# A four-batch transformer with experts: the last dense pass in two staggered halves, and the last attention's output product and norms moved ahead

**Profile.** How to read it: one execution, slowest core, us unless ns; L and a number is a source line. 1 busy time by engine, 2 the same in 40 slices (tenths; PEclk the granted TensorE clock), 3 DMA queues, 4 the chain that set the end, 5 groups by cost and what they waited for, 6 DMA issues and landing times. The chain is left out here.

```text
span 1198.0 us, 12343 instructions
## 1 busy us (share of the span) xinstructions
PE 825.7 (69%) x4364; PEld 463.9 (39%) x4364; DVE 692.4 (58%) x1392; ACT 365.8 (31%) x571; POOL 416.4 (35%) x507
## 2 busy tenths in 40 slices
PE   5266855988889788797978879677773358507820
PEld 2132323453346434443564444236332136305610
DVE  6393034797664789676558885744525842503426
ACT  2004820206822230483304128620310211203412
POOL 1002500206723136375211636721163112263743
PEclk9697986999999899898989999889886669658975
DMA  2793123000013101001120000020610000007875
GB/s 70 253 302 116 45 87 84 1 3 20 36 56 95 57 21 68 15 35 47 60 76 18 25 9 28 36 66 18 249 36 0 1 0 1 20 15 218 190 192 192
DMA packets 75686, 85.70 MB, mean 72 GB/s; under 512 B 15301, under 2 KB 60352, under 8 KB 75620
## 3 DMA queue, kind: packets, MB, share of 16 engines
q1 hardware_dynamic: 66568, 76.98, 20.2%
q0 software_dynamic: 8192, 6.74, 3.0%
q10 hardware_dynamic: 864, 1.18, 0.3%
HBM read 43.10 MB, written 42.92 MB: 72 GB/s over the span
## 5 line engine op out<-in xcount | busy, mean ns | idle before, releaser
L1086 DVE TENSOR_REDUCE negmax<-psum 128x2 f32<-128x256 f32 (+3 forms) x256 | 193.4, 816 | 27.7 <-PE psum L687 26.1
L955 POOL TENSOR_SCALAR_AFFINE_SELECT probs<-probs 128x256 f32<-128x256 f32 x256 | 143.1, 584 | 170.2 <-ACT probs L841 167.8
L841 ACT ACTIVATE probs<-psum 128x1024 f32<-128x1024 f32 x128 | 125.0, 1038 | 218.6 <-PE psum L698 217.9
L685 PE MATMUL psum<-kst,qst 128*128 128x128 bf16 (+3 forms) x512 | 119.1, 305 | 61.9 <-DMA qst<-probs 36.4
L938 POOL TENSOR_TENSOR rsB<-veB,mhalf 128x4 f32<-128x4 f32 (+1 forms) x32 | 27.4, 856 | 244.8 <-DVE veB L457 244.8
L971 POOL DMA_INDIRECT slots_d<-routed,idx x96 | 93.9, 978 | 47.6 <-issue 27.7
L718 PE MATMUL psum<-probs,vaug 128*32 128x512 f32 (+3 forms) x1024 | 86.5, 482 | 26.6 <-POOL probs L955 19.3
L687 PE MATMUL psum<-causal,identb 128*128 128x128 bf16 x512 | 99.3, 222 | 0.0
L685 PEld LDWEIGHTS psum<-kst,qst 128*128 128x128 bf16 x512 | 50.3, 99 | 123.6 <-issue 55.0
L698 PE MATMUL psum<-qst,kst 128*128 128x512 bf16 (+2 forms) x384 | 75.2, 327 | 23.8 <-ACT probs L841 14.9
L963 POOL TENSOR_TENSOR big<-big,z 128x512 f32<-128x512 f32 (+1 forms) x24 | 30.6, 1276 | 109.4 <-ACT z L827 70.4
(11 more groups left out here) (236 smaller groups left out, 1407.2 us busy)
## 6 DMA issues: line engine op xcount, KB each, us to landing
heads_d<-hout SPq DMA_DIRECT2D x32, 256.0 KB, 2.0
probs<-in_we SPq DMA_DIRECT2D x20, 384.0 KB, 6.5
acc_d<-x SPq DMA_DIRECT2D x3, 2176.0 KB, 17.1
qst<-probs SPq DMA_DIRECT2D x42, 128.0 KB
probs<-acc_d SPq DMA_DIRECT2D x7, 512.0 KB, 7.7
slots_d<-x SPq DMA_DIRECT2D x1, 3468.0 KB, 17.8
big<-slots_d SPq DMA_DIRECT2D x32, 96.4 KB, 5.2
kst<-probs SPq DMA_DIRECT2D x42, 64.0 KB
```

The source lines that it names most:

```text
L685: pe.matmul(psum[:, to, 0:(i + 1) * P], qst[:, j, i * P:(i + 1) * P], kst[:, par, j // 2, 0:(i + 1) * P], start=True, stop=True)
L841: act.activation(probs[:, at + par, 0:OWN], pflat[:, 1024 * par:1024 * par + OWN], ACT.Exp, scale=SCALE).then_inc(*sc_exp.up(1))
L955: pool.affine_select(out=blocks, in_=blocks, compare_op=ALU.is_ge, fill=0.0, base=0, pattern=[[0, 2], [1, P]], channel_multiplier=-1).then ...
L1086: dve.tensor_reduce(negmax[:, i, 2 * j:2 * j + 2], psum[:, to:to + 2, 0:(i + 1) * P], AX.X, ALU.max, negate=True).then_inc(*mx_rd.up(1))
```

**Starting point.**

- measured time, median of 3 runs: 1203.15 us (1201.09 to 1208.41)
- the profiled execution, its own time: 1199.77 us
- its span: 1198.0 us
- mean granted clock of TensorE over the span: 0.864
- PE busy: 825.7 us (69%)
- DVE busy: 692.4 us (58%)
- POOL busy: 416.4 us (35%)
- ACT busy: 365.8 us (31%)

**Task.**

```python
x = x + LN(attention(LN(x)))                       # 32 heads of 8, causal
x = x + LN(ffn(LN(x)))                             # silu(g) * u, 256 -> 704 -> 256
# RWKV: h = LN(LN(x)), xk, xv, xr = mixtures of h with h one token back
k, v = xk @ Wk.T, xv @ Wv.T
def step(carry, kv_t):
    aa, bb, pp = carry
    kt, vt = kv_t
    ww = time_first + kt
    p = jnp.maximum(pp, ww)
    e1 = jnp.exp(pp - p)
    e2 = jnp.exp(ww - p)
    out = (e1 * aa + e2 * vt) / (e1 * bb + e2)
    ww2 = pp + decay
    p2 = jnp.maximum(ww2, kt)
    e1b = jnp.exp(ww2 - p2)
    e2b = jnp.exp(kt - p2)
    return ((e1b * aa + e2b * vt, e1b * bb + e2b, p2), out)
sr = jax.nn.sigmoid(jnp.einsum('btc,dc->btd', xr, Wr))
x = x + jnp.einsum('btd,cd->btc', rwkv, Wo)        # rwkv = sr * out
kf = jnp.square(jax.nn.relu(jnp.einsum('btc,fc->btf', xk2, Wck)))
kv = jnp.einsum('btf,cf->btc', kf, Wcv)
x = x + jax.nn.sigmoid(jnp.einsum('btc,dc->btd', xr2, Wcr)) * kv
# experts: scores = sqrt(softplus(h @ gate_w.T)), the 6 largest of 32,
# at most 96 tokens for an expert in the order of the tokens
pos = jnp.cumsum(onehot, axis=0) - 1
valid = pos < CAP
```

**Change tried.** Two things are changed. In the iteration with the last attention (`ahead`), the output product of attention goes ahead of the receptance product `F_CR` on TensorE, and on VectorE its norm, the sum into `x2` and the next norm (now written to `hA`) go ahead of `mixing_out`. The sixth and seventh iteration are replaced by `finish()`: the last batch's dense stage in two halves of 256 tokens, the second some steps behind the first, with all eight PSUM banks in turn (two half products share a bank), the last product of the gate on VectorE instead of GpSimd, and the routing of the last batch in two parts of 12 indirect DMAs each. `before_of(k)` gives each part its own rows of `before`, whose size grows by one.

```diff
+            ahead = attend == B - 1
...
+                    if ahead:
+                        attention_out()
+                    if doB:
                         pe.wait_ge(*B_xs.to(5))
                         tokens(F_CR, wkv[5], wcr, NC)
...
+                    if doA and not ahead:
                         if not doB:
                             pe.wait_ge(later, 16 * N_LATER)
                         if doP:
                             pe.wait_ge(*A_qk.to(2))
-                        for j in range(NT):
-                            for k in range(NC):
-                                ins = pe.matmul(psum[:, j // 2, (j % 2) * C:(j % 2 + 1) * C], attT[:, k, j * P:(j + 1) * P],
-                                                wo0[:, k, :], start=(k == 0), stop=(k == NC - 1))
-                        ins.then_inc(*A_wo.up(1))
+                        attention_out()
...
+                    if ahead:
+                        deviations(A_var, 1, A_rs, veA, rsA)
+                        deviations(B_var, 5, B_rs, veB, rsB)
                     for i in range(4 if doB else 0):
-                        deviations(B_var, 5 + i, B_rs, veB, rsB, slice(i // 2 * 2, i // 2 * 2 + 2))
-                    if doA:
+                        deviations(B_var, 5 + ahead + i, B_rs, veB, rsB, slice(i // 2 * 2, i // 2 * 2 + 2))
+                    if doA and not ahead:
...
+                    if doB and not ahead:
                         mixing_out()
...
+                    if ahead:
+                        norm(hA, x2).then_inc(*A_next.up(1))
+                        mixing_out()
                     if shared:
                         shared_hidden()
                     if doB:
                         logits()
-                    if doA:
+                    if doA and not ahead:
                         norm(hB, x2).then_inc(*A_next.up(1))
...
+        def finish():
+
+
+            H = T // 2
+            b = B - 1
+            NG, CKS = 2 * NI, NF // 2
+            th = [r2[:, i // 2, H * (i % 2):H * (i % 2 + 1)] for i in range(4)]
+            FULL, PART = NT * TOPK, NT * TOPK // 2
+
+            order = [("T1", 0), ("T1", 1)] + [("GU", g) for g in range(8)] + [("RK", 0), ("DOWN", 0)]
+            order += [("GU", g) for g in range(8, NG)] + [("T2", 0), ("DOWN", 1), ("K", 0), ("V", 0), ("R", 0)]
+            order += [("T2", 1), ("K", 1), ("V", 1), ("R", 1), ("WO", 0), ("T3", 0)] + [("CK", q) for q in range(CKS)]
+            order += [("CR", 0), ("WO", 1), ("CV", 0), ("T3", 1)] + [("CK", q) for q in range(CKS, 2 * CKS)]
+            order += [("CR", 1), ("CV", 1), ("T4", 0), ("LG", 0), ("RK", 1), ("T4", 1), ("LG", 1)]
+            order += [("S", 0), ("S", 1), ("RK", 2), ("SD", 0), ("SD", 1)]
+            number = {name: n for n, name in enumerate(order)}
+            done = dict(number)
...
+            tiles_in = ((0, NT), (0, 2), (2, NT))
...
+                def fill(*name):
+
+                    n = number[name]
+                    if n >= 8:
+                        by, count = read_off[order[n - 8]]
+                        pe.wait_ge(*by.to(count))
+                    elif n >= 6:
+                        pe.wait_ge(*B_lg.to(0))
+                        pe.wait_ge(*B_sh.to(0))
+                    return fbank(*name)
...
+                def gate_up(g):
+
+                    h, m = divmod(g, NI)
+                    n = P if m < NI - 1 else ILAST
+                    to = fill("GU", g)
+                    for up, w in enumerate((wgate, wup)):
+                        for k in range(NC):
+                            ins = pe.matmul(to[0:n, H * up:H * up + H], w[:, k, m * P:m * P + n], hT[:, k, cols(h)],
+                                            start=(k == 0), stop=(k == NC - 1))
+                    ins.then_inc(*B_mm.up(1))
...
+                def channel_values(h, j):
+                    if j == 0:
+                        pe.wait_ge(*B_kf.to(CKS * (h + 1)))
+                    tokens("CV", h, big, wcv, NF, tiles=range(j, j + 1))
...
+                transposed("T1", 0, hA, A_next.to(0))
+                transposed("T1", 1, hA, A_next.to(0))
+                pe.wait_ge(*B_hT.to(1))
+                for g in range(NI):
+                    gate_up(g)
+                pe.wait_ge(*B_hT.to(2))
+                for g in range(NI, 8):
+                    gate_up(g)
+                ranks(0)
+                down(0)
+                for g in range(8, NG):
+                    gate_up(g)
+                transposed("T2", 0, hB, B_h.to(1))
+                down(1)
+                mixed(0)
+                transposed("T2", 1, hB, B_h.to(2))
+                mixed(1)
+                time_out(0)
+                transposed("T3", 0, hB, B_h.to(3))
+                channel_keys(0)
+                channel_receptance(0)
+                time_out(1)
+                channel_values(0, 0)
+                transposed("T3", 1, hB, B_h.to(4))
+                channel_values(0, 1)
+                channel_keys(1)
+                channel_receptance(1)
+                channel_values(1, 0)
+                transposed("T4", 0, routed, B_h.to(5))
+                channel_values(1, 1)
+                logits(0)
+                ranks(1)
+                transposed("T4", 1, routed, B_h.to(6))
+                logits(1)
+                shared_gate_up(0)
+                shared_gate_up(1)
+                ranks(2)
+                shared_down(0)
+                shared_down(1)
...
+                pool.wait_ge(*C_idx.to(1))
+                put_rows(0, 2)
+                dev(1, 0)
+                put_rows(2, 3)
+                dev(2, 0)
+                dev(3, 0, True)
+                put_rows(3, 8)
+                dev(4, 1)
+                put_rows(8, 9)
+                dev(5, 1)
+                dev(6, 1, True)
+                put_rows(9, 10)
+                values(0)
+                put_rows(10, 17)
+                dev(7, 0)
+                put_rows(17, 20)
+                values(1)
+                put_rows(20, FULL)
+                squares(0, 1, 2, 3)
+                dev(8, 1)
+                dev(9, 0)
+                squares(4, 5)
+                dev(10, 0)
+                squares(6, 7)
+                dev(11, 1)
+                dev(12, 1)
+                for k in (1, 2):
+                    pool.wait_ge(*C_idx.to(k + 1))
+                    put_rows(PART * (k - 1), PART * k)
+                pool.wait_ge(*C_put.to(16 * 2 * FULL))
...
+                def hidden(g):
+
+                    h, m = divmod(g, NI)
+                    n = P if m < NI - 1 else ILAST
+                    at = big[0:n, m, cols(h)]
+                    dve.wait_ge(*B_gate.to(g + 1))
+                    dve.scalar_tensor_tensor(at, at, gus[0:n, m:m + 1], fbank("GU", g)[0:n, H:T], ALU.mult, ALU.mult)\
+                        .then_inc(*B_hid.up(1))
...
+                def time_quotient(h):
+
+                    w0, w2, w3, k_, v_ = (wkv[i][:, :, cols(h)] for i in (0, 2, 3, 4, 5))
+                    at = H * h
+                    dve.wait_ge(*B_ex.to(4 * h + 4))
+                    dve.tensor_tensor(w0, w3, aa[:, :, at:at + H], ALU.mult)
+                    link(dve.tensor_tensor(k_, w3, bb[:, :, at:at + H], ALU.mult))
+                    dve.wait_ge(*B_ev.to(h + 1))
+                    dve.tensor_tensor(w0, w0, v_, ALU.add)
+                    link(dve.tensor_tensor(k_, k_, w2, ALU.add))
+                    link(dve.reciprocal(k_, k_))
+                    dve.wait_ge(*B_rt.to(h + 1))
+                    rt = flat(hB[:])[:, T * h:T * h + T].rearrange("p (k t) -> p k t", t=H)
+                    link(dve.scalar_tensor_tensor(k_, rt, 1.0, k_, ALU.add, ALU.mult))
+                    dve.scalar_tensor_tensor(w0, w0, 0.5, k_, ALU.mult, ALU.mult).then_inc(*B_rwkv.up(1))
...
+                def mixing_out(h):
+
+                    if h == 0:
+                        dve.wait_ge(*C_put.to(16 * FULL))
+                        link(dve.tensor_copy(routed[:, :, C], tok[:]))
+                    dve.wait_ge(*B_crt.to(h + 1))
+                    dve.wait_ge(*B_mm.to(made("CV", h)))
+                    dve.scalar_tensor_tensor(two(hB, h), two(hB, h), 1.0, tokens_of("CV", h), ALU.add, ALU.mult)\
+                        .then_inc(*B_cv.up(1))
+                    dve.wait_ge(*B_cv.to(h + 1))
+                    link(dve.scalar_tensor_tensor(two(z, h), two(hB, h), 0.5, two(z, h), ALU.mult, ALU.add))
+                    seen_var["out", h] = variances(z, h)
...
+                dve.wait_ge(*B_lg.to(0))
+                route_start(0)
+                gate(0)
+                route_root(0)
+                gate(1)
+                hidden(0)
+                gate(2)
+                hidden(1)
+                route_choose(0)
+                for g in range(3, 8):
+                    gate(g)
+                    hidden(g - 1)
+                route_slots(0)
+                swiglu_out(0)
+                gate(8)
```

(68 more changed lines are left out.)

417 lines of the change are left out of this document (416 added, 1 removed).

**Effect.** New time over old: 0.9658, so faster.

| | before | after |
|---|---|---|
| measured time, median | 1202.24 us (4 runs) | 1161.43 us (4 runs, 1158.82 to 1162.89) |
| ratio after to before, 95% interval | | 0.9658 (0.9632 to 0.9684) |
| the profiled execution: own time, span | 1199.77, 1198.0 us | 1160.95, 1159.2 us |
| PE busy | 825.7 us | 819.2 us |
| DVE busy | 692.4 us | 708.9 us |

The account below looks back on a forecast made before the run. The prediction took a dependency chain in the last dense pass, not any engine, to bound the time up to the experts. Scatters ending 47 us earlier, less 4 us allowance, gave 1203 - 47 + 4 = 1160 us, range 1147 to 1180.

Parts of the forecast that it names:

- the early scatters: Last batch's routing on POOL: twelve of 24 scatters, 1.28 us each, leave early and end near 1007.
- The sum: Whole kernel: 1203 - 47 + 4 = 1160 us; chance of being faster 0.95.
- the last scatter: End of POOL's scatters before the experts: near 1024 instead of 1071.8, put as 47 us earlier.
- VectorE's work in the pass: Last dense pass: half-size operations, the gate's last product and a third routing raise DVE's work from 93.8 to 112 us.
- The constant parts: After the last scatter: the experts' 116.8 us stay; the next stage had begun 9.4 us after the scatters.
- The first twelve scatters: On POOL: they can leave behind the last norm's power, near 992.
- The moved attention product as zero: Before the last pass: 3.62 us added, `mixing_out` 3 to 4 us later, norms leave the tail; sum zero.
- The pass's length: Last dense pass, first transpose to last indices: 158 us, so indices near 1008 instead of 1041.
- its 46 us: DVE's remaining waits in the pass: first gate products, first `DOWN`, ACT's reads, POOL's powers, tail behind `T4`; about 46 us.
- The allowance of 4 us: Taken off the 47 us gain for colder clocks and POOL's fixed order, with powers standing between scatters.
- The reason given for the gain: Last dense pass: one half's products run under the other's vector work, filling idle PE 24.70 us and DVE 25.76 us.
- The way it might have ended slower: DVE's and POOL's fixed orders hold each half for its partner; no scatter gain, about 1225 us; chance of slower 0.02.

**Why the time came out as forecast, and the reason only in part.**

**The main cause.** The kernel became 40.8 us faster because its last dense pass, from the first transpose to the start of the experts, went from 230.8 to 189.0 us. The largest single piece is the SwiGLU part, and it needs no stagger of the halves: with the same half-size instructions but both halves of every stage side by side, that stretch already took 46.4 us instead of 68.75, which is 22.4 us, and the kernel 1177.6 us. The other large piece is the stagger together with the early scatters: from that kernel to the full change the pass went from 205.7 to 189.0 us, 16.7 more. What the stagger buys is that the first half has its indices 24 us before the second (992.9 and 1016.8), so that twelve scatters run under the second half's work: with the stagger kept but all 24 scatters behind the last indices, the pass took 204.4 us, 15.4 more than in the full change. That 204.4 and 205.7 are nearly the same does not make the stagger alone worthless, as the kernel without it had not held its scatters back: the first twelve left at 1015.73, the second half's indices came at 1023.78. Had they waited for those, its pass would have taken some 9 us more, about 215 us (an estimate from these two times), so that the stagger without early scatters is worth about 10 us. No run takes out both.

**The sum was right: 1160 forecast, 1161.4 measured, with some luck.** The forecast had the last scatter end at 1024 instead of 1071.8, which it put as 47 us, and took 4 off, so 43. In the traces it ended at 1032.6, 39.1 us earlier, and the spans differ by 38.8; the medians differ by 40.8. Of the terms, the early scatters were put at twelve times 1.28 us; with all scatters behind the last indices the pass grew by 15.4 us, which is that. VectorE's work in the pass was put at 112 us and was 112.65. The constant parts (9.44 us between scatters and experts, 117 us of experts) stayed. The first twelve scatters left at 996.5 instead of 992, behind GpSimd's power for the last norm (995.62), though their indices were there at 992.9; that cost nothing, as the other twelve still had to wait 5.91 us for theirs.

**The moved attention product as zero: right.** With that part alone the kernel took 1203.54 us against 1202.13 (ratio 1.0008, 0.9987 to 1.0028), and without it the halves took 1163.65 us, not told apart from 1161.43. The norms left the tail, but the last sum of the channel mixing (`mixing_out`) began at 824.6 instead of 820.2, and the first transpose had to stand behind the shared expert's last product. It started at 853.03 against 850.40 before, a difference within the spread between traces: with the same instructions up to there it started at 849.93 in the kernel with the halves side by side.

**The pass's length was mis-sized by 6 us.** From the first transpose to the last indices the forecast had 158 us; 164.55 were measured to the scatter right behind them. VectorE waited 51.9 us where 46 were put. The forecast gives its 46 us as one figure, so which of its waits was too short is not shown, but two waits in the second half's routing, 3.57 and 2.38 us for ScalarE, are of this size. There the routing's exponential stands behind the shared expert's tanh, which waits for its product, and the logarithm behind the second tanh and a table load of 1.28 us. In the kernel with both halves side by side, where the tanh stands behind the routing, the first of these waits is 0.24 us and the second under 0.1 us. That order was not tried in the full change. The allowance of 4 us, meant for colder clocks and GpSimd's fixed order, covered most of it: a part of the hit on the total is luck. Timelines after, VectorE and then ScalarE:

```profile
1005.16 0.20 DVE L1958 TENSOR_SCALAR wkv<-wkv 128x64 f32<-128x64 f32 x1 [3.57 <-ACT wkv L1643]
...
1009.01 0.23 DVE L1965 TENSOR_TENSOR wkv<-wkv 128x64 f32<-128x64 f32 x1 [2.38 <-ACT wkv L1647]
```

```profile
1004.53 0.38 ACT L1655 ACTIVATE r<-psum 128x256 f32<-128x256 f32 x1 [4.28 <-PE psum L1546]
1004.81 0.25 ACT L1643 ACTIVATE wkv<-wkv 128x64 f32<-128x64 f32 x1
1006.96 0.38 ACT L1655 ACTIVATE r<-psum 128x256 f32<-128x256 f32 x1 [1.90 <-PE psum L1546]
1007.36 1.28 ACT L1647 ACT_TABLE_LOAD   x1
1008.65 0.26 ACT L1647 ACTIVATE wkv<-wkv 128x64 f32<-128x64 f32 x1
```

The first of the two waits in the kernel with both halves side by side:

```profile
1015.46 0.20 DVE L1948 TENSOR_SCALAR wkv<-wkv 128x64 f32<-128x64 f32 x1 [0.24 <-ACT wkv L1638]
```

**The reason given for the gain was the step that failed.** The forecast named the two longest idle times of the kernel before, TensorE's 24.7 us under the time mixing and VectorE's 25.8 us under the channel products, and said that one half's products would run under the other half's vector work. That overlap came: in the full change no such wait is above 10.05 us. But it is the smaller part of the gain. In the kernel with both halves side by side these waits were 30.04 and 23.73 us, and it was already 24 us faster than before; up to the last logits the stagger took only 8 us more off (156.1 to 148.2). The 22.4 us of the SwiGLU part stand in the forecast only inside its figure for the waits that remain; the reason it gives for the gain names another place.

**What shortened the SwiGLU part.** 15.7 of the 22.4 us lie ahead of its down product, which starts 22.9 instead of 38.6 us into the pass. One share is shown with its size: GpSimd's fixed order. Before, the third batch's scatters stood between the gate's products, and the down product waited 6.67 us for the last of these, the norm 5.25 us for its power. Moving these scatters alone in the kernel before took 10.2 us off the pass, 1194.4 against 1201.3 us. A second is shown without its size: TensorE can run ahead. The full change holds eight half products ready while VectorE routes the third batch; holding TensorE back until the product two before had been read through left one product under way, cost 17.1 us of the pass and made the time 1183.6 us. That undoes more than the change did, since the old two banks were freed earlier: in the kernel before, the three waits for them come to 4.9 us together, an estimate of what more banks could give there. The rest of the 12 us left over is argued, not shown: that the gate's last product went to VectorE, that the operations are of half size, and that TensorE, with fewer waits, had a higher granted clock (0.90 against 0.81 over the stretch, 34.5 us busy instead of 40.3 for the same products). None of these was tried alone.

**The way it might have ended slower** (each half held back until its partner is through) did not come about: VectorE's longest wait for TensorE is 10.05 us in the full change, and even without any stagger the kernel was faster than before.

**What to carry to other kernels.**

Before a wait is put down as what a restructuring will gain from, follow the in-order queues of the slower engines through the stage: here a GpSimd queue with 24 scatters between small products cost 10 us in a stretch in which the forecast looked for no gain. Splitting work also pays at its end, where a serial tail (24 indirect DMAs of 1.28 us) can start with half the data: with the tail held back until the last half was through, the pass took 204.4 us instead of 189.0. Before two versions are compared to price one thing, look whether they differ in a second: the version without the stagger (205.7 us) still let half of its tail start early, so the difference to 204.4 us is not the stagger's worth. To know which of several things that came together did it, put back one at a time: the version that kept the halves and dropped only the stagger changed the explanation, though the total had been forecast within 2 us.

**What the runs showed of the hardware.**

- TensorE's clock after a short wait. With the norm of the attention left in place, TensorE waited 2.94 us ahead of the pass, and was busy 2.38 of the 5.30 us before it; its granted clock from 850.6 to 854.2 was 0.54, nearly all of it at the 1.2 GHz level, and the first two groups of four products took 1.86 and 1.91 us; in the full change, with no wait ahead, the granted clock was 1.00 (2.4 GHz) and the same groups took 1.13 and 1.03 us. The Trainium skill says in "TensorE: Matmul & The Clock Gate", section "Loop structure matters more than you think", that matmuls should follow one another without long waits to stay at the higher clock; the traces agree. The whole effect was under 2 us here (an estimate from these rows).

Windows of PE and the others around the start of the pass, first with the norm of the attention left in place, then of the full change:

```profile
850.60:854.20 3.60, 3.54 (x9) 2.85 (x10) 0.00 (x0) 0.69 (x3) 0.00 (x0) 0.54 1.00 366
```

```profile
854.30:856.20 1.90, 1.83 (x8) 1.62 (x9) 0.00 (x0) 0.70 (x3) 0.00 (x0) 1.00 0.75 244
```

- A table load of ScalarE took 1.28 us, and the activation behind it began 0.01 us after its end (1008.64 and 1008.65), the load itself 0.02 us after the activation ahead of it (1007.34 and 1007.36). The Trainium skill, "ScalarE: Activation LUTs", section "What ACT_TABLE_LOAD costs", gives 1283 ns for the load, which agrees, and 1380 ns of drain on top for each switch, 2.66 us in all; no such second part shows in this trace, and the measurement decides.
- Splitting VectorE's operations was cheap: a half costs 0.69 us where the whole costs 1.23, and the halves, the gate's product, a third routing and about 1 us of the shared expert together made 18.8 us more of its work in the pass (112.65 against 93.84), while its waits fell from 97.1 to 51.9 us.
